# Written-out passes: the last tiles' softmax and output placed among the next pass's projections, no filler matmuls

**Profiler page.** The page is one execution under the profiler, slowest core; times in us unless marked ns, Lnnn a source line. Parts: engine busy times, 40 slices in busy tenths (PEclk is TensorE's granted clock), DMA queues, the critical chain, the costliest instruction groups (busy, mean ns, idle before and its releaser), DMA issues. The chain is left out here.

```text
span 1184.1 us, 23070 instructions
## 1 busy us (share of the span) xinstructions
PE 965.1 (81%) x8624; PEld 563.3 (48%) x8624; DVE 802.6 (68%) x1627; ACT 657.0 (55%) x1676; POOL 269.7 (23%) x198
## 2 busy tenths in 40 slices
PE   3788979688688987878769897978976889796895
PEld 2253452467335344356633534436762353534673
DVE  3645879498453697859827289786973539885985
ACT  1365557466436565747544656565663654674674
POOL 0322640000042372000103247000102307500000
PEclk9999989899689999889979998898978999987997
DMA  8010000774001010167301001037620100016650
GB/s 295 1 32 9 19 21 33 126 125 72 9 9 25 9 24 20 53 131 124 47 8 28 6 10 24 20 93 126 110 26 7 32 1 19 16 32 141 116 82 8
DMA packets 236477, 61.91 MB, mean 52 GB/s; under 512 B 221152, under 2 KB 231904, under 8 KB 236000
## 3 DMA queue, kind: packets, MB, share of 16 engines
q1 hardware_dynamic: 236352, 60.28, 25.2%
HBM read 45.45 MB, written 7.47 MB: 45 GB/s over the span
## 5 line engine op out<-in xcount | busy, mean ns | idle before, releaser
L2037 DVE TENSOR_REDUCE xnT<-PS 32x64 f32<-32x192 f32 x256 | 90.8, 355 | 35.8 <-ACT V L1914 32.6
L1663 PE MATMUL PS<-onehot,CX 128*96 128x512 bf16 x320 | 87.5, 407 | 32.4 <-DVE onehot L2012 28.5
L1898 ACT ACTIVATE KC<-PS 96x1024 bf16<-96x1024 f32 x64 | 65.0, 1016 | 59.0 <-PE PS L1663 58.9
L800 ACT ACTIVATE S<-PS,nmax 128x128 f32<-128x128 f32 x256 | 89.9, 396 | 13.1 <-DVE nmax L1036 13.1
L1883 POOL TENSOR_TENSOR SC<-SC,jrec 128x1280 f32<-128x1280 f32 x12 | 28.9, 2409 | 289.9 <-DVE jrec L2069 289.9
L1673 PE MATMUL PS<-onehot,XR 128*96 128x128 bf16 x1280 | 86.9, 225 | 1.1 <-DVE KR L2020 1.0
L1673 PEld LDWEIGHTS PS<-onehot,XR 128*96 128x96 bf16 x1280 | 80.6, 128 | 10.6 <-DVE KR L2020 7.4
L788 ACT ACTIVATE sq<-PS 128x512 f32<-128x512 f32 x64 | 38.1, 595 | 81.1 <-PE PS L448 60.5
L715 POOL TENSOR_TENSOR S<-S,rrec 128x1024 f32<-128x1024 f32 x32 | 60.7, 1896 | 78.3 <-DVE rrec L1041 78.2
L1701 PE MATMUL PS<-q3c,KC 96*128 96x128 bf16 x512 | 62.8, 227 | 14.7 <-DVE xnT L2037 11.7
L447 PE MATMUL PS<-hT,wts 128*128 128x512 f32 x128 | 70.3, 632 | 5.1 <-ACT hT L778 4.0
(11 more groups left out here) (246 smaller groups left out, 2278.2 us busy)
## 6 DMA issues: line engine op xcount, KB each, us to landing
q3c<-q_scratch SPq DMA_DIRECT2D x96, 96.0 KB, 3.3
q3r<-q_scratch SPq DMA_DIRECT2D x96, 96.0 KB, 3.7
idxb<-idx_scratch SPq DMA_DIRECT2D x32, 256.0 KB, 3.7
xn<-idx_scratch SPq DMA_DIRECT2D x32, 256.0 KB, 4.5
v<-v SPq DMA_DIRECT2D x56, 128.0 KB, 2.3
q_scratch<-q3s SPq DMA_DIRECT2D x16, 384.0 KB, 2.8
consts<-consts_dram SPq DMA_DIRECT2D x1, 2691.5 KB, 9.0
wts<-weights_dram SPq DMA_DIRECT2D x1, 2560.0 KB, 20.0
```

The costliest lines, as they stand in the source:

```text
L800: last = op(S[:, i, h, :], reg[:, h // 4, (h % 4) * P:(h % 4 + 1) * P], ACT.Exp, bias=nmax[:, i, h:h + 1], accum_out=rsum[:, i, h:h + 1])
L1663: last = mm(k.Z[0:96, e, :], k.CX[:, j, :], onehot[:, n % 2, j, e * 512:(e + 1) * 512], start=(j == 0), stop=(j == i))
L1898: op(KC[:, i % 2, :, :].rearrange("p t (g r) -> p t g r", g=GR)[:, :, :, q * RB:(q + 1) * RB], k.Z[0:96, :, :].rearrange("p a (r g t) -> p ...
L2037: last = ve.tensor_reduce(SN[32 * g:32 * g + 32, :, 8 * o:8 * o + 8].rearrange("p h t -> p t h"), part, AX.X, ALU.add)
```

**Starting point.**

| quantity | value |
|---|---|
| time, median of 3 | 1176.83 us |
| span of the profiled execution | 1184.1 us |
| the profiled execution's own time | not known; the three timed runs took 1185.62, 1176.71 and 1176.83 us |
| TensorE busy (matmul / weight load) | 965.1 us, 81% / 563.3 us, 48% |
| VectorE busy | 802.6 us, 68% |
| ScalarE busy | 657.0 us, 55% |
| GpSimd busy | 269.7 us, 23% |
| instruction queues | 1.21 and 0.42 MB |
| filler matmuls | 128 recorded, 0.379 us each (median) |

**Task.**

```python
def reference(x, ...):                       # x: (4, 512, 128)
    xn = _layernorm(x, axis=-1)
    s = _L0_attn_ref(xn, ...)                # 8 heads, each query sees its top 96 keys
    g = _silu(_L0_ffn_ref(xn, ...))          # 2 layers of windowed attention + gated MLP
    return x + s * g

# in _L0_attn_ref: c_kv and c_q are low-rank projections of xn
    I = sum_h relu(q_i . k_i) * idx_w        # index scores; local 64 keys always in, causal
    _, idx = top_k(I, 96)                    # so up to 32 "far" keys a query
    scores = (q_c . key_c[idx] + q_r . key_r[idx]) * scale
    attn = softmax(scores)
    out = (attn @ value[idx]) @ W_out
# in _L0_ffn_ref, each layer: qkv of the shifted input, l2norm, rotary, windows of 64, softmax, MLP
```

**Patch.** The device loop becomes four copies of the body, and the loop's barriers, the barriers between stages and the clearing of semaphores go; counts now run on from pass to pass. The late work of tiles 2 and 3 of a pass moves to functions that are called in `project` of the next pass, between its first eight query and key projections, and for the last pass in `finish`. The tiles of the late work get buffers that live through the whole kernel, and arrays of `project` share them. The next input's statistics are taken before tile 3's reductions, and all filler matmuls are gone.

```diff
-        with nc.Fori(0, B) as b:
-            with ExitStack() as kept:
...
-                with ExitStack() as scope:
-                    project(nc, b, k, scope)
-                nc.all_engine_barrier()
...
-                    bridge(nc, b, k, scope)
-                nc.all_engine_barrier()
...
-            nc.all_engine_barrier()
+        for b in range(B):
+            with ExitStack() as scope:
+                project(nc, b, k, scope)
+            with ExitStack() as kept:
...
+                    bridge(nc, b, k, scope)
...
+                    attend(nc, b, k, scope)
+        finish(nc, B - 1, k)
```

TensorE in `project`, and what left `attend` (the calls of `finish` are the same, without the projections):

```diff
             qk(0, 0)
             qk(0, 1)
+            if b:
+                probs_T(2)
             qk(0, 2)
+            if b:
+                weigh(2)
             qk(0, 3)
             qk(0, 4)
+            if b:
+                probs_T(3)
+                project_out(2)
+                turn_back(2)
             square_sums(0, 0)
             qk(0, 5)
+            if b:
+                weigh(3)
             qk(0, 6)
             qk(0, 7)
+            if b:
+                project_out(3)
+                turn_back(3)
...
             project_heads(1, 3)
-            spin(nc, k, k.Z[:, 1, :], 8)
...
             far_scores(3, 3)
             turn_back(1)
-            probs_T(2)
-            weigh(2)
-            probs_T(3)
-            project_out(2)
-            turn_back(2)
-            weigh(3)
-            project_out(3)
-            turn_back(3)
-            spin(nc, k, k.X[:, 0, :], 3)
```

ScalarE, then VectorE, then GpSimd in `project`:

```diff
             shift_input()
             squares(0, 0)
             squares(0, 1)
+            if b:
+                copy_PT(2)
+                join_exps(3)
             squares(0, 2)
             squares(0, 3)
+            if b:
+                copy_OT(2)
+                copy_PT(3)
             squares(0, 4)
             squares(0, 5)
+            if b:
+                copy_OT(3)
...
             shift_input()
+            if b:
+                join_max(3)
             sine_part(0, 0)
             cosine_part(0, 0)
+            if b:
+                spread_blocks(2)
             sine_part(0, 1)
             cosine_part(0, 1)
+            if b:
+                join_recips(3)
+                join_norm(3)
             sine_part(0, 2)
...
             cosine_part(0, 3)
+            if b:
+                gate_out(2)
+                spread_blocks(3)
+                add_residual(2)
             sine_part(0, 4)
...
             cosine_part(0, 6)
+            if b:
+                gate_out(3)
+                add_residual(3)
...
+            if b:
+                join_norm(2)
             add_parts(0, 0)
```

VectorE at the end of `attend`, and below it what the diff makes `finish`:

```diff
             add_residual(0)
+            if b < B - 1:
+                next_moments()
             take_scores(3, 0)
...
             add_residual(1)
+            if b < B - 1:
+                norm_next()
...
             join_max(3)
             spread_blocks(2)
-            next_moments()
-            recips(3)
-            norm_probs(3)
+            join_recips(3)
+            join_norm(3)
             spread_blocks(3)
-            norm_next()
```

```diff
+        def turned(i):
+            return (X, k.rX) if i < 2 else (Z, k.rZ)
...
+    def project_out(i):
+
+        rU.start(pe, b, f"so{i}", a.fT_ready, i + 1)
```

More of the change, by code:

```diff
@@ L176, in nth, with more, __init__, __call__ @@
-    def nth(self, job):
-        return self.jobs[job]
+        self.read = read(b, count)
+    def more(self, b, job):
+        self.jobs[b, job] = len(self.jobs) + 1
+    def nth(self, b, job):
+        return self.jobs[b, job]
+class Signal:
+    def __init__(self, sem, a_pass):
+        self.sem, self.a_pass = sem, a_pass
+    def __call__(self, b, count):
+        return self.sem, b * self.a_pass + count
 class Signals:
     def __init__(self, make):
[L185 to L303, removed]
@@ new lines, in sem @@
+        def sem(name, a_pass):
+            return Signal(make(name), a_pass)
+        self.x_kept = sem("x_kept", 1)
+        self.dve_step = make("dve_step")
+        self.xnT_ready = sem("xnT_ready", 1)
+        self.qi_ready = sem("qi_ready", 1)
+        self.ki_ready = sem("ki_ready", 1)
+        self.relu_ready = sem("relu_ready", 8)
+        self.pool_sum = sem("pool_sum", 9)
+        self.score_ready = sem("score_ready", 3)
+        self.far_idx_kept = sem("far_idx_kept", 3)
+        self.far_idx_ready = sem("far_idx_ready", 1)
@@ new lines, in __init__ @@
+        self.far_idx_stored = sem("far_idx_stored", 64)
+        self.hT_lo_ready = sem("hT_lo_ready", 4)
+        self.hT_hi_ready = sem("hT_hi_ready", 4)
+        self.sq_ready = sem("sq_ready", 16)
+        self.clip_ready = sem("clip_ready", 4)
+        self.lnn_ready = sem("lnn_ready", 4)
+        self.rn_ready = sem("rn_ready", 4)
+        self.parts_ready = sem("parts_ready", 16)
+        self.ab_ready = sem("ab_ready", 16)
+        self.normed = sem("normed", 16)
+        self.v_ready = sem("v_ready", 8)
@@ new lines, in __init__ @@
+        self.v_shifted = sem("v_shifted", 224)
+        self.max_ready = sem("max_ready", 8)
+        self.prob_ready = sem("prob_ready", 8)
+        self.recip_ready = sem("recip_ready", 8)
+        self.prob_normed = sem("prob_normed", 8)
+        self.pT_ready = sem("pT_ready", 8)
+        self.o_ready = sem("o_ready", 8)
+        self.x1_ready = sem("x1_ready", 2)
+        self.sqh_ready = sem("sqh_ready", 2)
+        self.lnh_ready = sem("lnh_ready", 2)
+        self.rstdh_ready = sem("rstdh_ready", 2)
@@ new lines, in __init__ @@
+        self.hn_ready = sem("hn_ready", 2)
+        self.gelu_ready = sem("gelu_ready", 6)
+        self.hid_ready = sem("hid_ready", 6)
+        self.x2_ready = sem("x2_ready", 2)
+        self.latent_queries = sem("latent_queries", 1)
+        self.latent_keys = sem("latent_keys", 1)
+        self.keys_zeroed = sem("keys_zeroed", 1)
+        self.ckvs_ready = sem("ckvs_ready", 1)
+        self.value_hi = sem("value_hi", 1)
+        self.value_rest = sem("value_rest", 1)
+        self.value_mid = sem("value_mid", 1)
@@ new lines, in __init__ @@
+        self.value_lo = sem("value_lo", 1)
+        self.pool_prod = sem("pool_prod", 1)
+        self.krT_ready = sem("krT_ready", 1)
+        self.kr_abs = sem("kr_abs", 1)
+        self.kr_exp = sem("kr_exp", 1)
+        self.kr_log = sem("kr_log", 1)
+        self.kr_soft = sem("kr_soft", 1)
+        self.even_split = sem("even_split", 12)
+        self.odd_split = sem("odd_split", 12)
+        self.soft_ready = sem("soft_ready", 2)
+        self.qc_ready = sem("qc_ready", 2)
+        self.abs_ready = sem("abs_ready", 2)
@@ new lines, in __init__ @@
+        self.expn_ready = sem("expn_ready", 2)
+        self.log_ready = sem("log_ready", 2)
+        self.qa_ready = sem("qa_ready", 2)
+        self.qb_ready = sem("qb_ready", 2)
+        self.rope_hi = sem("rope_hi", 2)
+        self.rope_rest = sem("rope_rest", 2)
+        self.rope_mid = sem("rope_mid", 2)
+        self.rope_lo = sem("rope_lo", 2)
+        self.content_kept = sem("content_kept", 2)
+        self.content_hi = sem("content_hi", 2)
+        self.content_rest = sem("content_rest", 2)
@@ new lines, in __init__ @@
+        self.content_mid = sem("content_mid", 2)
+        self.content_lo = sem("content_lo", 2)
+        self.edge_zeroed = sem("edge_zeroed", 1)
+        self.q3_stored = sem("q3_stored", 64)
+        self.x_loaded = sem("x_loaded", 16)
+        self.idx_loaded0 = sem("idx_loaded0", 128)
+        self.idx_loaded1 = sem("idx_loaded1", 128)
+        self.q3_loaded0 = sem("q3_loaded0", 384)
+        self.q3_loaded1 = sem("q3_loaded1", 384)
+        self.stack_ready = sem("stack_ready", 1)
+        self.onehot_ready = sem("onehot_ready", 16)
@@ new lines, in __init__ @@
+        self.kc_ready = sem("kc_ready", 16)
+        self.kr_far_ready = sem("kr_far_ready", 16)
+        self.lmasked = sem("lmasked", 4)
+        self.far_ready = sem("far_ready", 16)
+        self.vfar_ready = sem("vfar_ready", 16)
+        self.joined = sem("joined", 4)
+        self.far_turned = sem("far_turned", 4)
+        self.jmax_ready = sem("jmax_ready", 4)
+        self.bias_ready = sem("bias_ready", 4)
+        self.jprob_ready = sem("jprob_ready", 4)
+        self.jrecip_ready = sem("jrecip_ready", 4)
@@ new lines, in __init__ @@
+        self.jnormed = sem("jnormed", 4)
+        self.jpT_ready = sem("jpT_ready", 4)
+        self.blocks_zeroed = sem("blocks_zeroed", 1)
+        self.blocks_ready = sem("blocks_ready", 4)
+        self.oT_ready = sem("oT_ready", 4)
+        self.fT_ready = sem("fT_ready", 4)
+        self.out_ready = sem("out_ready", 4)
+        self.next_stats = sem("next_stats", 1)
+        self.next_var = sem("next_var", 1)
+        self.next_logvar = sem("next_logvar", 1)
+        self.next_rstd = sem("next_rstd", 1)
@@ L313, in spin, with late_on_tensor, probs_T, weigh @@
         nc.tensor.matmul(bank, k.spin_w, k.spin_x, start=True, stop=True)
+def late_on_tensor(nc, k, pe, b):
```

(197 more changed lines are left out.)

827 lines of the change are left out of this document (373 added, 454 removed).

**Estimate beforehand.** TensorE and VectorE share the bound inside a pass; at its end a chain of late work does. From 1177 us, minus 36 for three boundaries, minus 5 for stage ends, plus 1 for clock: 1137 us, range 1112 to 1158.

**After the run.** The kernel now needs 2.5% more time.

| | before | after |
|---|---|---|
| time, median | 1179.95 us (4 runs, 1176.71 to 1185.62) | 1210.38 us (4 runs, 1207.08 to 1214.12) |
| ratio to before | | 1.0253, 95% interval 1.0212 to 1.0293 |
| span of the profiled execution | 1184.1 us | 1205.3 us (that execution's time: 1207.08 us) |
| mean granted TensorE clock | 0.922 | 0.888 |
| TensorE at half clock, sum over the span | 184.9 us | 270.4 us |

The change made the kernel slower by 2.5%. The engines that don't follow TensorE's clock are busy nearly as long as before. The execution of the kernel before that was profiled is longer (span 1184.1 us) than the median time, and that of the kernel after is the shortest of its four: the two traces differ by 21.2 us where the medians differ by 30.4.

What follows compares the result with a forecast made beforehand.

Steps and rivals of the forecast that it cites:

- What bounds the kernel at a pass's end: Between passes: a chain of late work takes 33 us, three times; the change removes 24 us of each.
- The growth of the first projections: Next pass's first projections: late work moved in lengthens this stretch by 12 us, leaving net 12 us a boundary.
- The price of the fillers: Last tail: a lower TensorE clock without fillers costs 1 us; the rest is left to the range.
- The stage ends: Between stages: the removed barrier and filler give perhaps 0.7 us each, eight times, booked as 5 us.
- A reading that was off: Tail at a pass's end: 17 fillers of 0.379 us make 6.4 us of TensorE's busy time.
- The other side: Twelve stage starts without fillers: slow clock loses 4.5 us each, 54 in all, about 1190 us; chance of slower 0.03.

**Why the prediction was wrong.**

**The main cause.** The kernel became slower because the filler matmuls were taken out. From the kernel before, leaving out the fillers alone cost 2.2% (1207.9 us against 1181.2), which is nearly all of the change's 2.5% (1210.4 against 1180.0). In the changed kernel, putting back those at the stage ends (and in the last tail) gave 24 us, to 1186.5 us; new ones at TensorE's waits among the first projections, where the kernel before had none, gave 19 us more, to 1167.4 us against 1179.8 for the kernel before. So written-out passes with the late work moved are a gain of 1.1% only with both sets; with the old fillers alone they are none (ratio 1.0042).

**How the miss divides.** The prediction expected 40 us less; the two profiled executions differ by 21 us the other way. Of these 61 us, about 32 are the growth of the first projections, 27 are stages behind them (`bridge`, `attend`, the last tail, the start of the first pass), and 2 are the boundary itself.

**What bounds the kernel at a pass's end: right.** The prediction put the time from a pass's last reduction to the next pass's first projection product at 33 us and what would be removed at 24. It went from 34.4, 33.1 and 31.9 us at the three boundaries to 9.8 at each.

**The growth of the first projections: mis-sized, 12 us where it was 24.** The prediction let that stretch grow by 12 us, from the busy time of the late work alone: about 8 us for TensorE, 9 for VectorE, and ScalarE's exponentials. It grew from 24.8 to 48.5 us at the first two boundaries and to 45.3 at the third. With the clock held by fillers it was 40.5 us to a hundredth in three passes: so 8 us of the 24 were half clock, and 15.7 came at full clock. The busy time that came in was 11 us for VectorE (18.7 to 29.8, of which 2.05 are the longer shift copy, so the 9 was right) and 12 us for ScalarE (8.9 to 21.1), where the two copies of the weighed values, 3.6 us each, had been left out of the sum. The growth is more than any one engine's addition. The late work is a chain through three engines, put into queues that each run in order; cutting ScalarE's parts finer and shifting the others to match took back 3.3 us, and for the other 12 that reading is argued, not shown.

**The price of the fillers: the step that failed.** The prediction charged 1 us for the lower clock in the last tail and left the rest to the range, with the remark that the granted clock was 0.78 to 0.81 in the tail even with fillers. It priced them in the stretch where they stand, and there that was nearly right: leaving them out of the kernel before lengthened its three boundaries by 1.5 us in all. What a filler buys shows later. In that same kernel `bridge` grew by 9.8 us, `attend` (first one-hot to last reduction) by 8.6, and the first projections with the way to the row maximum by 5.1; the mean of the first group of float32 matmuls of 128x512 went from 0.63 to 0.66 us. In the changed kernel that mean was 0.69, half-clock time went from 185 to 270 us, and `bridge` grew from 148.4 to 158.8 us over four passes; the fillers at the stage ends took it to 146.1.

**The stage ends: wrong sign.** The prediction booked 5 us of gain for the barriers and fillers that go between stages (its own 0.7 us, eight times, are 5.6). VectorE's wait in front of `bridge` fell from 1.65 to 1.21 us, so what went there is worth some 0.4 us a time, but `bridge`, which follows, got 10.4 us longer in all.

**A reading that was off.** The prediction counted 17 fillers in the tail as 6.4 us of TensorE's time, at 0.379 us each. Back to back they overlap: the 8 and the 9 took 2.65 and 2.87 us, 5.5 in all. Nothing in the sum hangs on it.

**The other side.** The prediction named this mechanism as the way to a slower kernel, 4.5 us lost at each of twelve stage starts and 1190 us in the end. The mechanism was right, its place only in part: the largest single part, 22 of the 40 us by which the changed kernel's trace gets shorter with all fillers, lay among the projections, where late work waits in TensorE's queue and the clock falls in mid-stretch. The chance given to it, 0.03, was far too small for a change that takes out a part whose only work is to hold the clock, on a kernel where TensorE is busy 81% of the span.

**What is left open.** By the measured terms, three boundaries times (23.3 - 15.7) is 23 us of gain with the clock held; measured are 12.4 between the medians and 18.9 between the two profiled executions, so some of what is missing is the scatter of executions. `attend` took back 10 us of what was won elsewhere: its time from first one-hot to last reduction was 348.7 us before, 361.2 after, and still 358.6 with all fillers. The next input's statistics, 1.25 us in each of three passes, moved into it, and VectorE's one-hots in it took 3.1 us more in sum (89.0 to 92.1 us): the first one-hot of every pass now runs beside GpSimd's work and takes 2.17 us, where the median is 0.48. Without its fillers the kernel before had 357.3 there, so the clock is a part of the loss, but 65 us of half clock with all fillers against 59 before doesn't settle how large a part.

**What to carry to other kernels.**

Before fillers are taken out, look for the matmuls that run after them and price those at both clocks, not the stretch in which the fillers stand; and run the kernel without them once: here the boundaries between passes, where 24 of the 41 of a pass stood, showed only 1.5 us of the 27 that they brought. When work is moved into a stretch that kept TensorE busy, look at where TensorE will then wait in its queue: the waits cost themselves and then the clock of what follows. A late chain through several engines cost more here, in a full stretch, than its largest busy time (15.7 us at full clock against 12), so budget it by its chain, try cutting its long parts finely (3.3 us here), and put fillers at its waits (19 us here).

**What the runs showed of the hardware.**

The clock falls behind a wait, and so a short wait is paid later. In the kernel after, TensorE's gaps ended at 616.58, 624.19 and 637.16 us of the span (2.58, 1.84 and 2.31 us long), and each was followed within 1 us by half clock: two short stretches inside the window from 617.5 to 638.0 us (mean clock 0.83), and then 17 us from 638.0 on, through which it was busy 17.00 us of 17.00. Why the clock stayed down so long in the third case, under full load, no run here shows. The Trainium skill, "TensorE: Matmul & The Clock Gate", section "Part 1: The HAM clock gate", says that the array's clock is gated by how busy TensorE has lately been; the traces agree in that it falls behind gaps, and in that there are stretches at 1.2 and 2.4 GHz and nothing between, but in the third case it came back only after 17 us of full busy time. Its section "Why this matters for your kernels" advises no long gaps between bursts; here the gaps were 1.8 to 2.6 us, several in a row, and the clock fell all the same.

The shift copy of 64x512 took 2.47 us in the three passes that carry late work, and 0.42 us in the first pass and in the kernel with the late work apart. In the kernel after it began 0.13 us behind the start of a GpSimd multiply of the late softmax, and ended 0.29 us behind its end; first the timeline of GpSimd, then the next instruction of VectorE's, behind the copy at 598.79 that stands further up.

```profile
598.66 2.31 POOL L435 TENSOR_TENSOR late<-late,jrec 128x1280 f32<-128x1280 f32 x1
```

```profile
601.19 0.43 DVE L386 STREAM_TRANSPOSE late<-soft_kr 128x256 f32<-128x256 f32 x1
```

From the start of the copy to the pass's first projection product it was 6.4 us, and 4.3 to 4.6 us in the same passes with the late work apart: about 2 us, three times. The same shows in four copies of 32x256, once beside a GpSimd instruction and once with GpSimd idle:

```profile
606.77 1.26 POOL L869 TENSOR_TENSOR kN<-pa,pb 128x512 f32<-128x512 f32 x1 [5.79 <-DVE pa L1201]
```

```profile
607.07 2.37 DVE L408 COPY late<-PN 32x256 f32<-32x256 f32 x4
...
622.28 1.53 DVE L408 COPY late<-PN 32x256 f32<-32x256 f32 x4
```

And in both kernels one one-hot of each pass, beside GpSimd's multiply of 2.58 us, took 2.55 us where the median is 0.48. The Trainium skill, "SBUF — State Buffer", section "SBUF: two separate sides", states that VectorE's second port pair is shared with GpSimd and held for a whole instruction; the traces agree, with these durations. No run here moved the multiply alone, so as a cause it is argued from the times.
